# Layer 0's recurrence: gates two units ahead, traces one unit ahead, one subtraction on GpSimd, squares of d in PSUM

### Which function is being tuned?

```
forget_gate = jax.nn.sigmoid(x_ri @ Wf + bf + 2.0)
input_gate = jax.nn.sigmoid(x_ri @ Wi + bi)
delta = jax.nn.softplus(x_ri @ Wd + bd) * 0.1
...
Bx_r = Br * x_r - Bi_ * x_i
Bx_i = Br * x_i + Bi_ * x_r
inp_r = delta[..., :c] * input_gate[..., :c] * Bx_r
inp_i = delta[..., c:] * input_gate[..., c:] * Bx_i
def step(h_state, _):
    h_r, h_i = h_state
    Ah_r = Ar * h_r - Ai * h_i
    Ah_i = Ar * h_i + Ai * h_r
    return ((fg_r * Ah_r + inp_r, fg_i * Ah_i + inp_i), None)
(h_r, h_i), _ = jax.lax.scan(step, h0, None, length=T)   # T = 16
```

### What does the change do?

Gates f and i of a unit are computed two units ahead (three buffers for `xnT` and `fi`), trace and determinant on GpSimd one unit ahead (two buffers each for `nt` and `d`), with their squares `tt` and `st`. The part of `c2M` that subtracts goes to GpSimd; its other part is joined with the product that made `pM2`, so `pM` becomes two instructions. `D` and `E` are written to PSUM, in the banks of `pD`. On VectorE `g` goes ahead of `fm` (`apply_f`), and `c1M` behind `pN`.

```diff
-P_STEPS = "fs p nt d".split()
-V_STEPS = "m1 m2 g nT c1M v T2 c1N c2N b4 e4 pN c2M b a pM beta alpha w av n1 n2".split()
+P_STEPS = "fs p nt d c2M".split()
+V_STEPS = "m1 m2 g nT v T2 c1N c2N b4 e4 pN c1M b a pM2 pM1 beta alpha w av n1 n2".split()
...
+        D, E = pD[:, 0, :], pD[:, 1, :]
...
             def delta(u):
-                after(pe, v_done, vn(u - 1, "g"))
+                pe.wait_ge(a_done, an(u, "ev"))
+                after(pe, v_done, vn(u - 1, "e4"))
...
             def gates(u):
-                pe.wait_ge(a_done, an(u, "ev"))
-                after(pe, fm_done, u - 1)
-                half(u, 0)
-                delta(u)
-                turn(u)
-                after(pe, out_done, 2 * (u - 1))
-                half(u, 1)
+                def fresh(v, j):
+                    pe.wait_ge(a_done, an(v, "ev"))
+                    if j == 0:
+                        after(pe, fm_done, v - 2)
+                        after(pe, a_done, an(v - 1, "fi0"))
+                    else:
+                        after(pe, out_done, 2 * (v - 2))
+                        after(pe, a_done, an(v - 1, "fi1"))
+                    half(v, j)
+                if 0 <= u < UNITS:
+                    delta(u)
+                if u + 1 < UNITS:
+                    fresh(u + 1, 0)
+                if 0 <= u < UNITS:
+                    turn(u)
+                if u + 1 < UNITS:
+                    fresh(u + 1, 1)
...
             def a_sum(u):
+                after(pe, a_done, an(min(u + 2, UNITS - 1), "fi0"))
...
             for u in range(UNITS):
-                squares(u)
-                if u + 1 < UNITS:
-                    normalise(u + 1)
+                if u + 2 < UNITS:
+                    normalise(u + 2)
+                squares(u)
+                if u + 1 < UNITS:
+                    traces(u + 1)
                 if u:
                     take(u - 1)
                 if u + 1 < UNITS:
-                    gates(u + 1)
+                    delta(u + 1)
+                if u + 2 < UNITS:
+                    gates(u + 2)
...
                 step("m2", lambda: tts(w2c(M2), w2c(xn), pair(Bi), ALU.mult))
+                v.wait_ge(a_done, an(u, "sp"))
+                step("g", lambda: tts(wc(SP), wc(flat(pD[:, :, :])), i_full, ALU.mult), True)
                 if u:
                     apply_f(u - 1)
-                v.wait_ge(a_done, an(u, "sp"))
-                step("g", lambda: tts(wc(SP), wc(flat(pD[:, :, :])), i_full, ALU.mult), True)
...
-                step("c2M", lambda: tsc(c2M, st, -0.25, d, ALU.add, ALU.subtract))
+                step("c1M", lambda: tsc(c1M, nt[u % 2], -1.0, d[u % 2], ALU.add, ALU.mult))
                 step("b", lambda: tsc(b_, pN2, 1.0, e4, ALU.add, ALU.subtract))
                 step("a", lambda: tsc(a_, pN1, 1.0, e4, ALU.add, ALU.subtract))
-                step("pM", lambda: tts(two("pM1"), view(b_, [0, 2], [1, HALF]), two("c1M"), ALU.mult))
-                step("beta", lambda: tts(beta, a_, pM2, ALU.add), True)
+                v.wait_ge(p_done, pn(u, "c2M"))
+                step("pM2", lambda: tsc(pM2, c2M, -0.25, b_, ALU.add, ALU.mult))
+                step("pM1", lambda: tts(pM1, b_, c1M, ALU.mult))
+                step("beta", lambda: tts(beta, a_, pM2, ALU.add))
```

More of the change, by code:

```diff
@@ L457, in _ @@
                 scale(j)
-P_STEPS = "fs p nt d".split()
-V_STEPS = "m1 m2 g nT c1M v T2 c1N c2N b4 e4 pN c2M b a pM beta alpha w av n1 n2".split()
+P_STEPS = "fs p nt d c2M".split()
+V_STEPS = "m1 m2 g nT v T2 c1N c2N b4 e4 pN c1M b a pM2 pM1 beta alpha w av n1 n2".split()
 V = {n: i + 1 for i, n in enumerate(V_STEPS)}
 KV = len(V_STEPS)
[L464 to L467, removed]
+A_STEPS = "ev D E TT sT sq tt st sp fi0 fi1".split()
 def layer0(nc, x, x1, x1n, tabs, tab_out, x_in, t_in, s):
@@ L488, in layer0 @@
         tab = [staged_tab(s, i) for i in range(2)]
-        xnT = [sb(f"xnT{i}", [P, SW, P]) for i in range(2)]
-        fi = [sb(f"fi{i}", [P, SW, 2 * C]) for i in range(2)]
+        NG = 3
+        xnT = [sb(f"xnT{i}", [P, SW, P]) for i in range(NG)]
+        fi = [sb(f"fi{i}", [P, SW, 2 * C]) for i in range(NG)]
         ld = sb("ld", [P, FULL])
@@ L499, in layer0 @@
         x1_out = sem("x1_out")
-        pe_z, pe_xn, pe_bx, pe_m, pe_fin = (
-            sem(n) for n in ("pe_z", "pe_xn", "pe_bx", "pe_m", "pe_fin"))
+        pe_f, pe_d, pe_xn, pe_bx, pe_m, pe_fin = (
+            sem(n) for n in ("pe_f", "pe_d", "pe_xn", "pe_bx", "pe_m", "pe_fin"))
         v_done, a_done, p_done, fm_done, out_done = (sem(n) for n in ("v_done", "a_done", "p_done", "fm_done", "out_done"))
         block = ctx.enter_context(nc.Block())
-        NAMES = "fs p nt d tt st D E nT TT sT T2 sq b4 e4 c1N c2N c1M c2M pN1 pN2 pM1 pM2 b a beta alpha".split()
+        NAMES = "fs p nt0 d0 nt1 d1 tt st nT TT sT T2 sq b4 e4 c1N c2N c1M c2M pN1 pN2 pM1 pM2 b a beta alpha".split()
         tmp = sb("tmp", [P, len(NAMES), HALF])
-        fs, p, nt, d, tt, st, D, E, nT, TT, sT, T2, sq, b4, e4, c1N, c2N, c1M, c2M, pN1, pN2, pM1, pM2, b_, a_, beta, alpha = (
+        fs, p, nt0, d0, nt1, d1, tt, st, nT, TT, sT, T2, sq, b4, e4, c1N, c2N, c1M, c2M, pN1, pN2, pM1, pM2, b_, a_, beta, alpha = (
             tmp[:, i, :] for i in range(len(NAMES)))
+        nt, d = (nt0, nt1), (d0, d1)
+        D, E = pD[:, 0, :], pD[:, 1, :]
         def two(name):
@@ L520, in vn @@
             return u * KV + V[name] if u >= 0 else 0
-        def an(u, name):
-            return u * KA + A[name] if u >= 0 else 0
+        a_order, a_at = [], {}
+        for u in range(-2, UNITS):
+            for name in A_STEPS:
+                unit = u + {"ev": 2, "tt": 1, "st": 1, "t1": 1, "sp": 1, "fi0": 2, "fi1": 2}.get(name, 0)
+                if 0 <= unit < UNITS:
+                    a_order.append((name, unit))
+                    a_at[name, unit] = len(a_order)
+        def an(u, name):
+            return a_at[name, u] if u >= 0 else 0
+        p_order, p_at = [], {}
+        for u in range(-1, UNITS):
+            for name in P_STEPS:
+                unit = u + (0 if name in ("c1M", "c2M") else 1)
+                if 0 <= unit < UNITS:
+                    p_order.append((name, unit))
+                    p_at[name, unit] = len(p_order)
         def pn(u, name):
-            return u * KP + P_STEPS.index(name) + 1
+            return p_at[name, u] if u >= 0 else 0
         def x_rows(u):
@@ L584, in turn @@
                     for w in range(4):
-                        last = pe.transpose(pT[:, j, w * P:(w + 1) * P], xnT[u % 2][:, 4 * j + w, :], s["ident"][:, :])
+                        last = pe.transpose(pT[:, j, w * P:(w + 1) * P], xnT[u % NG][:, 4 * j + w, :], s["ident"][:, :])
                 last.then_inc(pe_xn, 1)
@@ L592, in half @@
                     for w in (2 * bank, 2 * bank + 1):
-                        last = pe.matmul(pZ[:, bank, (w % 2) * 256:(w % 2) * 256 + 256], xnT[u % 2][:, w, :],
+                        last = pe.matmul(pZ[:, bank, (w % 2) * 256:(w % 2) * 256 + 256], xnT[u % NG][:, w, :],
                                          s["wfi"][:, :], start=False, stop=w % 2 == 1)
-                last.then_inc(pe_z, 1)
+                last.then_inc(pe_f, 1)
             def delta(u):
-                after(pe, v_done, vn(u - 1, "g"))
+                pe.wait_ge(a_done, an(u, "ev"))
+                after(pe, v_done, vn(u - 1, "e4"))
                 for bank in range(2):
@@ L602, in delta @@
                     for w in range(4):
-                        last = pe.matmul(pD[:, bank, w * C:(w + 1) * C], xnT[u % 2][:, 4 * bank + w, :],
+                        last = pe.matmul(pD[:, bank, w * C:(w + 1) * C], xnT[u % NG][:, 4 * bank + w, :],
                                          s["wd"][:, :], start=False, stop=w == 3)
-                last.then_inc(pe_z, 1)
+                last.then_inc(pe_d, 1)
             def gates(u):
-                pe.wait_ge(a_done, an(u, "ev"))
-                after(pe, fm_done, u - 1)
-                half(u, 0)
-                delta(u)
-                turn(u)
-                after(pe, out_done, 2 * (u - 1))
-                half(u, 1)
+                def fresh(v, j):
[15 more added lines that the diff above has]
+                    fresh(u + 1, 1)
             def part(ap, i):
@@ L624, in a_sum @@
             def a_sum(u):
+                after(pe, a_done, an(min(u + 2, UNITS - 1), "fi0"))
+                if u + 2 >= UNITS:
+                    pe.wait_ge(fm_done, u)
                 pe.wait_ge(v_done, vn(u, "n1"))
@@ L641, in start @@
             def start(u, j):
+                pe.wait_ge(a_done, an(min(u + 2, UNITS - 1), "fi1"))
+                if u + 2 >= UNITS:
+                    pe.wait_ge(out_done, 2 * u)
                 pe.matmul(pZ[:, 2 + j, :], s["ident"][:, :], av[:, j * 512:(j + 1) * 512], start=True, stop=False)
@@ L653, in finish @@
                 last.then_inc(pe_fin, 1)
+            gates(-1)
             gates(0)
```

(76 more changed lines are left out.)

### Where does the old version spend its time?

The page is one execution under the profiler, slowest core; times in us unless marked ns, Lnnn a source line. Parts: engine busy times, 40 slices in busy tenths (PEclk is TensorE's granted clock), DMA queues, the critical chain, the costliest instruction groups (busy, mean ns, idle before and its releaser), DMA issues. The chain is left out here.

```text
span 1273.2 us, 12924 instructions; the slowest of 8 cores (1262.8 to 1273.2 us)
## 1 busy us (share of the span) xinstructions
PE 1040.0 (82%) x4498; PEld 673.0 (53%) x4498; DVE 1009.1 (79%) x1414; ACT 767.1 (60%) x866; POOL 420.5 (33%) x355
## 2 busy tenths in 40 slices
PE   2856048899898989898898989852999999987996
PEld 2846025565555556565555555521454444447886
DVE  1578949999999999999999999952678888753443
ACT  0667836666767767666767667620367766774442
POOL 0155741313132221313131222301344444434775
PEclk9888568999999999999999999985899999997998
DMA  5768790214252052421522324019678877617997
GB/s 162 256 232 308 293 345 19 91 66 128 108 160 108 17 177 107 123 91 71 177 91 92 103 108 129 31 47 202 149 174 193 184 181 171 153 44 179 327 323 230
DMA packets 121071, 195.67 MB, mean 154 GB/s; under 512 B 3844, under 2 KB 96926, under 8 KB 113054
## 3 DMA queue, kind: packets, MB, share of 16 engines
q1 hardware_dynamic: 121006, 194.84, 51.1%
HBM read 122.73 MB, written 72.09 MB: 153 GB/s over the span
## 5 line engine op out<-in xcount | busy, mean ns | idle before, releaser
L999 PE MATMUL pC<-xn,tp 112*128 112x512 f32 x512 | 233.4, 610 | 0.0
L834 POOL TENSOR_TENSOR tmp<-fi 128x512 f32<-128x512 f32 x32 | 40.7, 1271 | 495.4 <-DVE n L812 483.0
L1184 POOL TENSOR_SCALAR xn<-xg,rstd_x,nmr_x 112x1024 f32<-112x1024 f32 (+1 forms) x128 | 105.8, 846 | 198.7 <-PE pC L999 114.2
L999 PEld LDWEIGHTS pC<-xn,tp 112*128 112x128 f32 x512 | 96.3, 194 | 108.8 <-issue 106.0
L622 PE MATMUL pZ<-n,nident 128*128 128x512 f32 x192 | 97.2, 616 | 61.0 <-DVE n L811 61.0
L711 ACT ACTIVATE tmp<-tmp 128x512 f32<-128x512 f32 x128 | 77.2, 626 | 100.3 <-POOL tmp L837 99.3
L593 PE MATMUL pZ<-first,xnT 128*128 128x256 f32 x512 | 133.8, 384 | 0.0
L1153 DVE TENSOR_TENSOR hs<-zt,pC 64x512 f32<-64x512 f32 x128 | 86.8, 678 | 30.1 <-ACT zt L1044 27.5
L691 ACT ACTIVATE fi<-pZ 128x1024 f32<-128x1024 f32 x64 | 65.6, 1024 | 73.7 <-PE pZ L593 73.3
L593 PEld LDWEIGHTS pZ<-first,xnT 128*128 128x128 f32 x512 | 99.2, 194 | 20.0 <-issue 0.6
L1044 ACT ACTIVATE zt<-pC 64x512 f32<-64x512 f32 x128 | 75.8, 593 | 53.2 <-PE pC L999 44.0
(11 more groups left out here) (149 smaller groups left out, 2329.6 us busy)
## 6 DMA issues: line engine op xcount, KB each, us to landing
xg<-x SPq DMA_DIRECT2D x32, 896.0 KB, 8.0
tabs<-tabs SPq DMA_DIRECT2D x8, 2560.0 KB, 12.4
stage<-tabs SPq DMA_DIRECT2D x16, 1280.0 KB, 8.0
stage<-in_x SPq DMA_DIRECT2D x8, 2048.0 KB, 12.2
stage<-in_x SPq DMA_DIRECT2D x16, 1024.0 KB, 9.7
x<-ot SPq DMA_DIRECT2D x8, 2048.0 KB
x1t<-x1n SPq DMA_DIRECT2D x32, 512.0 KB, 10.2
out_y<-x1t SPq DMA_DIRECT2D x32, 512.0 KB, 8.1
```

The lines of the kernel that those rows point to most:

```text
L999: last = pe.matmul(pC[c // 2 % NPS][:, c % 2, :, :], tp[g % NTP][:, cc, dist, :], xn[g % 2][:, cc, :, :, dist:dist + K], start=dist == 0, ...
L1184: p.tensor_scalar(view(dst[:, 0, b, 0, to:to + 1], [K + 1, BLK], [BLK * B * (K + 1), CG], [1, k1 - k0]), src[:, :, b, :, k0:k1], rstd[0:KI ...
```

### How fast was the old version?

| what | value |
|---|---|
| time, median of 3 | 1279.92 us (1279.62 to 1281.23) |
| profiled execution, its own time | 1275.29 us |
| its span on the slowest core | 1273.2 us |
| PE, DVE, ACT, POOL busy, whole span | 82%, 79%, 60%, 33% |
| DVE busy between 350 and 400 us, inside layer 0 | 48.27 of 50 us |
| the same between 500 and 550 us | 48.82 of 50 us |
| mean of 13 stretches, 180 to 850 us, PE, DVE, ACT, POOL | 46.25, 49.17, 33.87, 12.22 us busy |
| granted TensorE clock, 230 to 800 us | 1.00 of full |
| ScalarE: table load; sigmoid; softplus; the two copies of `take` | 1.28; 1.02; 1.01; 2.00 and 1.08 us |
| wait of ScalarE's copy to `ot` for the store of x1 | 9.8 us in 6 cases, longest 1.9 |

### What happened to the run time?

The edit cost 12.3% of the run time.

The changed kernel takes 1436.8 us (two runs, 1435.27 and 1438.35; the median of all four is 1448.27) against 1279.77 us before: 1.1229 times as long, 95% interval 1.1192 to 1.1267. The forecast was 1275 us, within 1266 to 1280.

What follows compares the result with a forecast made beforehand. VectorE was taken to set the pace in layer 0, with a new wait before `v` for TensorE; a unit of 20.27 us, 0.25 less, saves 8 us over 31 units, 3 are lost to x1's store: 1275 us, within 1266 to 1280.

Steps and rivals of the forecast that it cites:

- The gain: VectorE, each unit: `c2M` leaves, 0.60 us; wait before `fm` goes, 0.46; `beta` gives about 0.1; splitting `pM` costs about 0.07.
- Gate f ready 11.8 us after `v`: ScalarE: `take` begins 4.1 us after `v`, its chain adds 7.7; `a_sum` needs gate f at 13.1 us.
- The strongest way to a slower kernel: ScalarE 2.1 us later every unit: `a_sum` waits 0.8, unit 21.1 us, about 1297 us; chance of slower overall 0.13.
- `v` can't start before 8.5 us after `n1`: TensorE: 1.36 us from `n1` to `a_sum`, then eight products until 7.10 us after its first; `v` reads their sums.
- The new wait before `v`: VectorE: there 7.5 us after `n1`, it waits 1.0 us for the sums TensorE makes in `pT`.
- 31 units of 0.25 us less are 8 us: Layer 0: a unit takes about 20.27 us instead of 20.52, which saves 8 us over 31 units.
- less 3 for the store of x1: ScalarE: `take` waits up to 1.9 us for that store in some units; a few tenths lost, 3 us in all.

### Why was the prediction wrong?

The main cause: one wait on GpSimd, which the forecast had not followed. The changed program lets GpSimd's product `d` for the next unit wait for VectorE's step `c1M` of the unit in work, though that step reads the other of the two buffers of `d`. With this one wait moved back by a unit, and nothing else touched, the kernel took 1279.1 us in place of 1436.8 us, 0.9992 times the kernel before (0.9968 to 1.0017).

The damage comes in three parts, worked out from the runs in between. The shares hold for this order of adding them:

- `d` runs late, beside VectorE's step `a`. Both of that step's operands lie in SBUF, and it takes 1.76 us instead of 0.68. With `c2M` put ahead of `d` on GpSimd, so that only `d` was late, the kernel took 1330.7 us: 52 us over the one with the wait moved. Units took 21.32 and 23.03 us by turns, where a typical one took 20.26 with the wait moved. In both, 1.08 us are the step itself; the 1.7 us that every second unit has more came with TensorE's clock, at 0.67 of full there.
- `c2M` stands behind `d` in GpSimd's order, and VectorE's `pM2` waits 1.17 us for it. With `c2M` behind `d` but two buffers for `st`, so that only VectorE depended on it, the kernel took 1398.2 us, another 67 us; here TensorE's clock was low in nearly every unit (0.54 of full in one of them).
- ScalarE's square `st` of the next unit may not overwrite what `c2M` still reads. It waits 6.29 us, and behind it stand the copies of `take`, softplus and gate f. TensorE's `a_sum`, which needs gate f, starts 2.1 us later after `n1` for it. That is the last 39 us, from 1398.2 to 1436.8. It is 1.2 us a unit and not 2.1, in part because the first four instructions of `a_sum` were shorter again, 2.0 to 3.6 us where they took 2.8 to 3.75 without this wait.

Point by point:

- The gain: `c2M` leaves VectorE, 0.60 us a unit, and from `v` to the next `n1` the work stays at some 11.75 us. This is the step that failed. The forecast took the result of GpSimd as always ready, and counted only what left VectorE. From `v` to `n1` passed 14.07 us: 1.08 more in `a` and 1.17 of waiting for `c2M`. From `n1` to the next `v` passed 10.61 us in place of the 8.5 in the sum, with `a_sum` late. GpSimd was idle two thirds of the time, but its instructions run in order, each with its own waits, and the wait for `c1M` stood in the changed program, in a line that the diff above doesn't print.
- Gate f ready 11.8 us after `v`. This sum began from `take` at 4.1 us after `v`. In the changed kernel `take` began 10.0 us after, because the square `st` ahead of it waited for `c2M`. With the wait moved, `take` began 4.3 us after `v`, and `a_sum` had gate f in time in all but the first unit and one with a late store.
- The strongest way to a slower kernel: ScalarE late, `a_sum` waits 0.8 us for gate f, 1297 us. This way was there, but it is one of three, and the delay was 2.1 us. What made ScalarE late, the wait for `c2M`, was not in the forecast.
- `v` can't start before 8.5 us after `n1`, from there to the next `n1` 11.75, a unit 20.27. This holds as soon as the wait is moved: `v` started 8.50 us after `n1` (479.86 to 488.36 us of the span), the next `n1` 11.75 us after that (at 500.11), a unit of 20.25. The new wait before `v`, due to TensorE's eight products, is real. It was 0.50 us and not 1.0, mostly because the step `nT` ahead of it took 1.01 us beside GpSimd instead of 0.69.
- 31 units of 0.25 us less are 8 us, less 3 for the store of x1. With the wait moved a typical unit gained 0.28 us, 8.7 us over 31, and little of it reached the end: from ScalarE's first normalising to the last `n1` passed 665.8 us, where it was 667.2 before (medians of the eight cores). The forecast left out the start of the layer: the second half of the first unit's gates and the first half of the next one's now go ahead of the first turned input on TensorE. From ScalarE's first normalising to the first `m1` passed 8.4 to 9.8 us before, on the eight cores, and 12.9 to 15.2 us with the wait moved, 5.7 us more in the medians. The last unit, for which TensorE has no more gates to compute, took 22.0 to 22.9 us instead of 20.5, and one unit with a late store on the slowest core 23.40 us.

### What carries over to other kernels?

Work handed to an idle engine is free only if its inputs are there in time and its order lets it run: follow each of its waits in the new program to the step that ends it, and then each reader of its result, also the writer that needs its operand's buffer free. With two buffers the wait should name the last reader of the same buffer; a wait for a step one unit too late turned the work ahead into a chain through all four engines here. A deeper pipeline pays its longer start once, here 5.7 us against 0.28 us a unit, so count the units.

### What did the runs show of the hardware?

**A narrow VectorE step beside GpSimd.** In the changed kernel the step `a` (128x512), with all operands in SBUF, took 1.76 us in place of 0.68 beside GpSimd's `d`, in the median of its 32 cases. It began at 486.06, `d` ended at 487.27, and `a` ended 0.55 us later, close to its own cost of 0.60. `c2M`, which began while `a` was at work, took 1.72 us for 1.28. `fm`, which has one operand in PSUM, kept 1.21 us beside GpSimd with the wait moved, and `m1` and `m2`, with one operand in PSUM too, 1.22. In the kernel before, GpSimd's four instructions ran beside just such steps, so its rows showed none of this. The Trainium skill, "SBUF — State Buffer", section "Who interferes with whom", says that a VectorE instruction with two inputs in SBUF contends with a GpSimd instruction that reads SBUF. The same page's "Summary: rules for kernel authors" says that the one that is issued second is blocked until the first is done. These rows agree, down to the 0.55 us left after `d`.

**TensorE's clock.** Before the change TensorE idled about 1.7 us ahead of `a_sum`, and with the wait moved 1.19 us; the clock stayed at 1.00 in those stretches and the first four instructions took 1.95 us. With 2.27 us of idleness they took 1.95 and 2.6 to 2.9 us by turns (granted clock 1.00 and 0.67). With 3.52 us they took 2.8 to 3.75 us in all but the first unit, the clock at 0.54 and 0.56 in two of those stretches, nearly the lower level of 1.2 GHz. So a delay on VectorE was paid twice: as itself, and by slower products on the path to `v`. Why two units with the same idleness fare differently, the rows do not tell.
